# Expert part: VectorE's first low half moved ahead of the sums of the block just done, and its later steps one unit on

### Which function is being tuned?

```
x = layernorm(x + attention(x))
logits = x @ wr.T                      # 8 experts
vals, idx = top_k(logits, 2)
gating = softmax over the two
cap = 5120                             # slots of one expert
...
xg = x_pad[dispatch]                   # rows of the tokens of an expert
h = gelu(xg @ w1[e] + b1[e])           # 256 -> 1024
y = h @ w2[e] + b2[e]                  # 1024 -> 256
out = segment_sum(y * gate, token)
x = layernorm(x + out)
```

### What was edited?

In every block but the late one, VectorE makes the low half of unit 0 first, then adds up and takes mean and variance, makes the low half of unit 1, then the factors and the finished rows, and then the low halves of units 2 and 3. Before, the sums stood ahead of unit 0 and the factors and rows ahead of unit 1. ScalarE copies the kept rows into `base` after the high half of unit 1 and no longer after that of unit 0. The late block keeps its order on both engines, and no work is added or removed.

```diff
                 # ScalarE
-                def body(n, e, eu, late_base=0):
+                def body(n, e, eu, late_base=1):
...
                 # VectorE
-                    if not late:
-                        add_up(n)
-                        base_of(n)
-                        spread(n)
                     for g in range(UNITS):
                         dve.wait_ge(h_hi_done, n * UNITS + g + 1)
                         V.tensor_tensor(h_lo[:, g, :], h_ps[:, g, :], h_hi[:, g, :].bitcast(F), ALU.subtract).then_inc(h_lo_done, 1)
-                        if late and g == 1:
+
+                        if g == (1 if late else 0):
                             add_up(n)
                             base_of(n)
                             spread(n)
-                        if g == (2 if late else 0):
+                        if g == (2 if late else 1):
                             factors(n)
                             finish_rows(n)
```

### What did one profiled run look like?

One profiled execution on the slowest core, in us unless ns is written; L12 is line 12 of the kernel. 1 busy time (PEld: TensorE's weight loads), 2 busy tenths in 40 slices (PEclk: granted clock), 3 DMA queues, 4 the chain that ended last, 5 costly groups with the idle time before them and its releaser, 6 DMA issues.

```text
span 2202.3 us, 51124 instructions
## 1 busy us (share of the span) xinstructions
PE 2065.6 (94%) x16208; PEld 1987.5 (90%) x16209; DVE 1453.6 (66%) x4360; ACT 1242.5 (56%) x2769; POOL 1249.6 (57%) x1321
## 2 busy tenths in 40 slices
PE   6999999997778999999999999999999999999996
PEld 5888888887768999999999999999998899999996
DVE  3777877776556667667668666766655576665554
ACT  3566666564544656655556655656555555655553
POOL 1276666667745556556555556555555465555553
PEclk9999999999899999999999999999999999999998
DMA  5233334332131212112112111211121121111111
GB/s 180 82 129 126 128 124 142 117 125 88 59 108 59 81 42 87 48 44 89 48 48 90 55 54 57 84 66 50 56 94 53 51 65 63 63 64 59 63 63 41
DMA packets 102241, 173.30 MB, mean 79 GB/s; under 512 B 26179, under 2 KB 70430, under 8 KB 102064
## 3 DMA queue, kind: packets, MB, share of 16 engines
q0 software_dynamic: 45104, 84.59, 12.0%
q1 hardware_dynamic: 57088, 88.18, 11.7%
HBM read 120.52 MB, written 68.97 MB: 86 GB/s over the span
## 4 chain that ended last, share of the span: by engine, by line
PE 46%; issue 10%; POOL 6%; DVE 2%; ACT 2%; DMA 1%; another core or an unknown queue 1%; POOLq 1%; DVEq 1%; ACTq 0%
PE y_ps L1653 23%; PE h_ps L1637 21%; POOL rows L1369 2%; PE tb_ps L1618 2%; POOL out L1390 1%; POOL base L1382 1%; DMA rows<-x_rows,pick_idx 1%; ACT h_ps L1458 1%; POOL rstd_b L1375 1%; DVE h_lo L1570 1%; POOLq L68 1%; DMA out<-y,put_idx 0%; DVE y_raw L1504 0%; DVE y L1537 0%
## 5 line engine op out<-in xcount | busy, mean ns | idle before, releaser
L1458 ACT ACTIVATE h_ps<-h_ps,b_sb 128x256 f32<-128x256 f32 x1000 | 403.8, 445 | 519.3 <-PE h_ps L1637 493.6
L1653 PE MATMUL y_ps<-w_hi,h_hi 128*128 128x256 f32 x2000 | 575.7, 288 | 25.4 <-DVE h_lo L1570 24.6
L1637 PE MATMUL h_ps<-bt_hi,w_hi 128*128 128x256 f32 x2000 | 561.0, 280 | 7.4 <-issue 5.7
L1637 PE MATMUL h_ps<-bt_lo,w_hi 128*128 128x256 f32 x2000 | 560.0, 280 | 2.4 <-issue 2.4
L1653 PE MATMUL y_ps<-w_lo,h_hi 128*128 128x256 f32 x2000 | 560.7, 280 | 0.0
L1637 PE MATMUL h_ps<-bt_hi,w_lo 128*128 128x256 f32 x2000 | 559.5, 280 | 1.0 <-issue 1.0
L1653 PE MATMUL y_ps<-w_hi,h_lo 128*128 128x256 f32 x2000 | 560.0, 280 | 0.0
L1653 PEld LDWEIGHTS y_ps<-w_hi,h_hi 128*128 128x128 f32 x2000 | 378.3, 189 | 39.2 <-DVE h_lo L1570 38.3
L1637 PEld LDWEIGHTS h_ps<-bt_hi,w_hi 128*128 128x128 f32 x2000 | 376.7, 188 | 9.2 <-issue 7.1
L1570 DVE TENSOR_TENSOR h_lo<-h_ps,h_hi 128x512 fp32r<-128x512 f32 x500 | 333.9, 683 | 74.0 <-ACT h_hi L1461 68.9
L1637 PEld LDWEIGHTS h_ps<-bt_lo,w_hi 128*128 128x128 f32 x2000 | 376.8, 188 | 4.2 <-issue 4.2
(11 more groups left out here) (276 smaller groups left out, 3648.5 us busy)
## 6 DMA issues: line engine op xcount, KB each, us to landing
xt_raw<-in_x_t SPq DMA_DIRECT2D x32, 512.0 KB
x_raw<-in_x SPq DMA_DIRECT2D x64, 256.0 KB
w_raw<-in_w SPq DMA_DIRECT2D x16, 1024.0 KB
x_rows<-x_sb SPq DMA_DIRECT2D x32, 512.0 KB
out<-alone SPq DMA_DIRECT2D x32, 512.0 KB
slot_table<-entry,where POOLq DMA_INDIRECT x256
out<-y,put_idx POOLq DMA_INDIRECT x253
rows<-x_rows,pick_idx POOLq DMA_INDIRECT x250
```

The source lines that it names most:

```text
L1458: nc.scalar.activation(half, half, ACT.Gelu_apprx_tanh, bias=b1_sb[:, bass.ds(e * FT + 2 * g + i, 1)]).then_inc(gelu_done, 1)
L1637: ins = nc.tensor.matmul(h_ps[:, g, (f % 2) * BLK:(f % 2 + 1) * BLK], w[:, c:c + P], v[:, k, :], start=(i == 0), stop=(i == 3 * DK - 1))
L1653: ins = nc.tensor.matmul(y_ps[:, t, :], v[:, g, h:h + P], w[:, c:c + D], start=(f == 0 and t == 0 and part == 0), stop=(f == FT - 1 and t ...
```

### How long did it take before?

| What | Value |
|---|---|
| Median time of 3 runs | 2194.17 us (2193.49 to 2221.36) |
| Profiled execution: its own time, its span | 2204.36 us, 2202.3 us |
| TensorE matmul busy | 2065.6 us, 94% of the span |
| VectorE busy | 1453.6 us, 66% |
| ScalarE busy | 1242.5 us, 56% |
| GpSimd busy | 1249.6 us, 57% |
| TensorE busy from 1300 to 1500 us | 198.00 of 200 us, at full granted clock |
| Low halves (`h_lo`) | 500, 683 ns each, so 125 blocks |
| Idle time of VectorE ahead of low halves, waiting for high halves | 68.9 us |

### What happened to the run time?

The edit cost 10.7% of the run time.

The change made the kernel slower: 2435.23 us median (2425.21 to 2439.76) against 2197.45 us (2193.22 to 2221.36) of the kernel before in the same runs, a ratio of 1.1066, with a 95% interval from 1.1034 to 1.1099. That is 238 us, five times what was forecast.

A forecast was written before the change was run, and what follows sets the result against it. TensorE was taken to bound the expert part; 35 us inside blocks + 12 us at expert starts + 4 us for the block after - 5 us won = 46 us, so 2240 us was predicted, range 2212 to 2262 us.

The forecast's parts named there:

- That TensorE bounds the part and hardly waits: Inside an expert TensorE hardly waits; low halves cost it only 17.6 us in 41 waits, so moving VectorE work wins little.
- The step that failed: New order laid over one old block: first high half ends at 1498.64, unit 2's low half near 1504.53.
- The waits inside a block: At unit 2's down multiplication TensorE waits about 0.2 us plus some 0.1: 0.3 us over 117 blocks, 35 us.
- the prediction's strongest rival: Unit 2's margin some 0.2 us finer, nothing waits inside an expert, rows in time: 2185 us; chance of within 2% 0.45.
- The start of an expert: At each expert's start finished rows come some 2.3 us later, delaying the next rows: 1.5 us on 8 experts, 12 us.
- the block after: The block after an expert's start, where ScalarE is late already: about 4 us lost.
- The gain: 5 us won where sums held up the first low half, set against the losses.

### Why was the prediction wrong?

The prediction was 2240 us (2212 to 2262 us), and 2435.23 us was measured, against 2197.45 us before.

**The main cause.** The change takes away a break on GpSimd, and without that break TensorE's semaphore signals come late. Before, GpSimd issued two gathers of sums and two scatters, was idle for 1.5 us because the next indices were not there yet, and then issued two gathers of rows. With VectorE's new order the root of the variance, which GpSimd makes ahead of those DMAs, comes later, and the six indirect DMAs follow on each other, 0.30 us apart. Then the signal that the first unit of the hidden layer is ready comes 1.95 us behind its last matmul in the median. In 113 of 124 blocks ScalarE's gelu starts over 2 us behind the block's first matmul (called late below), at 3.66 us in the median and not at 1.72 us. All four low halves end 1.9 us later than in the same kernel with the break put back, TensorE waits for them, and a block takes 14.07 us and not 11.84 us. From the start of one matmul to the next, the step ahead of `down` of units 0, 1 and 2 takes 0.32, 0.99 and 1.01 us in the median and took 0.12, 0.03 and 0.12 us before: 2.05 of the 2.23 us. The proof is the changed kernel with 1.4 us of useless work between the scatters and the gather of rows: 2241.28 us, 194 us less, with the gelu late in 2 blocks. The same useless work ahead of the gathers of sums, where it leaves the six DMAs together, gave 2347.63 us, with the gelu late in 114 blocks. That is still 88 us less than the changed kernel, as the row of DMAs then lies otherwise against TensorE's work and the gelu starts at 2.30 us in the median block. With VectorE's part alone the kernel took 2433.00 us.

**It keeps itself going.** So the traces read: a late signal makes the sums, the root and the DMAs late, and so the next gather of rows again stands right behind the scatters. What starts it was not tried. With only ScalarE's copy one unit later, the old order of VectorE fell into the same state, in 112 blocks, at 2327.78 us; with the break put back that same kernel had 7 such blocks and took 2173.53 us.

**That TensorE bounds the part and hardly waits: right on average, but 31 blocks were missed.** The kernel before already had the late gelu in 31 of 124 blocks, 24 of them in two stretches of 11 and 13 consecutive blocks. Its timeline in one of those (first matmul at 1645.98) shows it, and it was there to be read:

```profile
1643.67 1.01 POOL L1390 DMA_INDIRECT out<-y,put_idx  x1 [0.31 <-issue]
1644.98 1.00 POOL L1369 DMA_INDIRECT rows<-x_rows,pick_idx  x1 [0.30 <-issue]
1646.28 0.98 POOL L1369 DMA_INDIRECT rows<-x_rows,pick_idx  x1 [0.30 <-issue]
...
1648.55 0.81 ACT L1458 ACTIVATE h_ps<-h_ps,b_sb 128x256 f32<-128x256 f32 x2 [5.55 <-PE h_ps L1637]
```

There the gelu starts at 2.57 us. Such blocks took 13.12 us on average, the others 11.82 us: 31 times 1.3 is 40 us that were already lost before the change.

**The step that failed: that everything on ScalarE and TensorE stays where it was, so that the new order can be laid over the old block.** I kept the start of the first high half (1498.04 in a block that began at 1495.48, 2.56 us in) and moved only VectorE's rows. I saw that the finished rows, and with them the scatters, come some 2.3 us later, but asked only whether the next rows would still land in time. That the same shift closes GpSimd's break, and what that does to the other engines, is not in the sum. It is the missing term of 194 us.

**The waits inside a block: the size was right.** Unit 2's low half was to end 9.05 us behind the block's first matmul, and TensorE to lose 0.3 us in each of 117 blocks, 35 us. In the changed kernel with the break put back that low half ended 9.13 us behind the first matmul in the median block. The matmul of unit 2's `down` began late in 112 blocks, 0.35 us behind the matmul ahead of it in the median where 0.12 us is usual, 37 us over all blocks. The median block took 12.15 us against 11.84 us, 0.31 us more. So the prediction's strongest rival, that nothing waits inside an expert, did not come true.

**The start of an expert: mis-sized.** I gave it 12 us for rows that land later. With the break put back TensorE waited 32.2 us for rows in 15 places, against 4.3 us in 6 before. Part of that is the useless work's own, since it delays the gathers by 1.4 us: the kernel with VectorE's old order and the same useless work waited 12.5 us in 9 places. That leaves about 20 us for the new order, against the forecast 12 us and 4 us for the block after.

**That 2241.28 us is so near 2240 us is partly luck.** The break also removed late blocks that the kernel before had. Against the kernel with the same useless work, ScalarE's new order and VectorE's old one (2173.53 us), VectorE's new order costs 68 us, not 46 us. The 37 us inside the blocks and the 20 us for rows make 57 of them; the rest is not traced.

**The gain.** 5 us was set against the loss, for sums that held up the first low half. No run showed it apart. In a block whose signals are on time there was nothing to win: TensorE takes up the first low half when the fourth unit of the hidden layer is done, 5.69 us into the block, and it was ready at 4.07 us before. Of the 17.6 us that TensorE waited for low halves before, 16.2 us lay in blocks with a late gelu, 9.8 us of them ahead of the first low half. So the waits that the earlier first low half was to take away stood almost only where signals were late.

### What carries over to other kernels?

When work moves on one engine, follow it to the engine that issues the DMAs and look at how those DMAs now stand to each other, not only at when their data lands: idle time there may be what keeps another engine's signals on time. When an engine waits for a TensorE result, compare the start of the waiter with the shown end of the last matmul: here 0.14 us was usual, and 2 us was a late signal, which the row of waits still put down to TensorE. And look for stretches of the trace in which a block already takes longer than the others, since a state that a kernel falls into now and then is the one that a small shift can make permanent.

### What did the runs show of the hardware that was not expected?

Signals of TensorE come late when GpSimd has issued several indirect DMAs without a break. From 700 to 2150 us, for signals due within 1.4 us of the start of an indirect DMA: how many came over 0.3 us late, by engine, and by the place of that DMA in its row (DMAs under 1.7 us from start to start count as one row).

```
                 first or second    third or later
before  TensorE    101 of 420         274 of 281
        VectorE     67 of 673          19 of 168
        ScalarE     45 of 677           9 of 200
changed TensorE      7 of 142         326 of 336
        VectorE      3 of 433          16 of 345
        ScalarE     10 of 513           7 of 22
```

From the third DMA of a row on nearly every signal of TensorE is late. Behind the first few are (5 of 198 before, 0 of 54 changed), behind the second some (94 of 216 and 7 of 88). Some records of increments are missing from the traces, so a signal can be matched to a later one's increment. That moves TensorE's counts by a few, but can make up many of the late ones of the other two engines, and ScalarE's 7 of 22 settle nothing. A clean case is the kernel with only ScalarE's copy moved: ScalarE's semaphore for the kept rows has all its 126 increments there, 95 of them behind the third or a later DMA, and none is late.

It is the place in the row and not the kind of DMA: while the changed kernel gathers rows as the fifth and sixth DMA, 134 of 136 signals of TensorE are late; with the break put back the same gathers are the first and second, and 1 of 217 is.

The break does not make all signals punctual. With it put back 204 of 216 behind the third or fourth DMA are still late, but nearly all of them tell that a unit's `down` is done. VectorE waits for the last unit's alone, late by 0.6 us in the median, and still had the first low half done in time; the signal of the hidden layer's unit 0 is late in 2 of 122 blocks. In the kernel before, too, most late ones told of `down` or of the transposed rows. The change moved the row of DMAs over the one signal that the block's chain starts with.

When the late ones come is also regular. Of 374 in the changed kernel, 196 come behind the start of the sixth DMA, mostly 1.7 to 2.1 us after it, 82 behind that of the fifth, mostly 0.2 to 0.4 us after it, and 75 behind that of the fourth, mostly 0.2 us after it.

Why it happens stays open: no run shows what TensorE's signal shares with GpSimd's indirect DMAs, whether it is the issuing or the moving of the data that matters, or how short a break is still enough. Breaks of 1.50 to 1.61 us (medians) were enough here. In the changed kernel with the useless work ahead of the gathers of sums, the signal was late by 0.6 us in some blocks and 2.0 us in others, with the row of DMAs in the same place: it came soon after the start of the fifth DMA or of the sixth. What decides between the two is not explained either.
